# Eviction of the transposed int8 codes moved from VectorE to ScalarE, and a 128-row load cut into four column pieces

**Profiler page.** One profiled execution on the slowest core, in us unless ns is written; L12 is line 12 of the kernel. 1 busy time (PEld: TensorE's weight loads), 2 busy tenths in 40 slices (PEclk: granted clock), 3 DMA queues, 4 the chain that ended last, 5 costly groups with the idle time before them and its releaser, 6 DMA issues.

```text
span 2709.2 us, 32367 instructions; the slowest of 8 cores (2702.8 to 2709.2 us)
## 1 busy us (share of the span) xinstructions
PE 1827.8 (67%) x11296; PEld 1166.6 (43%) x11392; DVE 924.7 (34%) x2026; ACT 1012.9 (37%) x1605; POOL 603.7 (22%) x264
## 2 busy tenths in 40 slices
PE   0348766666778666667787666667876666678751
PEld 0126544444455444444554444445543444455420
DVE  1223333333333333333333333333333333333332
ACT  2133333444343334444333344443333444433333
POOL 0001222221122222221222222212222222122220
PEclk9999887788888878778887878788887877888875
DMA  4220000011000000001000000000000011100000
GB/s 147 63 38 9 16 24 32 32 32 32 32 9 31 24 32 32 32 32 32 20 20 25 31 32 32 32 32 21 19 32 24 32 32 32 32 29 12 24 16 31
DMA packets 28496, 83.87 MB, mean 31 GB/s; under 512 B 4272, under 2 KB 4272, under 8 KB 28336
## 3 DMA queue, kind: packets, MB, share of 16 engines
q1 hardware_dynamic: 19456, 47.73, 6.4%
q0 software_dynamic: 8880, 34.08, 3.1%
HBM read 48.24 MB, written 33.56 MB: 30 GB/s over the span
## 4 chain that ended last, share of the span: by engine, by line
PE 39%; ACT 23%; issue 16%; DVE 15%; POOL 3%; DMA 2%; DVEq 1%; ACTq 1%; SPq 0%; POOLq 0%
PE psm L407 26%; PE psm L453 8%; ACT big L556 4%; DVE big L571 4%; ACT big L634 3%; DVE stats L638 3%; ACT big L647 3%; POOL Ab L470 3%; ACT big L611 3%; ACT stats L490 2%; DVE big L615 2%; ACT big L515 1%; ACT big L369 1%; PE pstq L383 1%; ACT big L598 1%
## 5 line engine op out<-in xcount | busy, mean ns | idle before, releaser
L407 PE MATMUL psm<-wch,big 128*128 128x512 bf16 x1953 | 508.5, 400 | 13.9 <-issue 6.6
L542 PE MATMUL psm<-big,wbh 128*128 128x256 bf16 x4096 | 474.7, 273 | 2.1 <-DVE big L372 2.1
L542 PEld LDWEIGHTS psm<-big,wbh 128*128 128x128 bf16 x4096 | 401.4, 98 | 56.1 <-issue 2.5
L364 PE MATMUL pstx<-idf,big 128*128 128x128 f32 x512 | 135.3, 419 | 382.8 <-DMA big<-x 373.7
L462 ACT ACTIVATE Ab<-psm,zcol,stats 128x512 f32<-128x512 f32 x128 | 99.0, 774 | 667.0 <-PE psm L453 663.0
L407 PEld LDWEIGHTS psm<-wch,big 128*128 128x128 bf16 x2048 | 209.5, 103 | 263.1 <-issue 47.7
L470 POOL TENSOR_TENSOR Ab<-Ab,csbc 128x1024 f32<-128x1024 f32 x64 | 150.5, 2351 | 637.6 <-ACT Ab L462 637.6
L383 PE MATMUL pstq<-idb,big 128*128 128x128 bf16 x512 | 74.9, 301 | 314.5 <-DVE big L650 176.4
L364 PEld LDWEIGHTS pstx<-idf,big 128*128 128x128 f32 x512 | 95.2, 223 | 391.8 <-issue 391.6
L423 DVE SCALAR_TENSOR_TENSOR big<-psm,big 128x512 f32<-128x512 f32 x128 | 88.5, 692 | 513.2 <-PE psm L407 499.0
L453 PE MATMUL psm<-qrs,big 128*128 128x512 bf16 x1023 | 243.9, 381 | 6.1 <-ACT Ab L462 5.1
(11 more groups left out here) (72 smaller groups left out, 1838.5 us busy)
## 6 DMA issues: line engine op xcount, KB each, us to landing
y<-big POOLq DMA_DIRECT2D x32, 1024.0 KB, 7.0
big<-x SPq DMA_DIRECT2D x32, 512.0 KB, 3.5
big<-x SPq DMA_DIRECT2D x64, 256.0 KB, 5.3
big<-wbT SPq DMA_DIRECT2D x1, 4096.0 KB, 22.1
big<-wcT SPq DMA_DIRECT2D x1, 4096.0 KB, 16.8
big<-rhs SPq DMA_DIRECT2D x1, 4096.0 KB, 16.0
gbc<-gamma SPq DMA_DIRECT2D x1, 512.0 KB, 6.9
bbc<-beta SPq DMA_DIRECT2D x1, 512.0 KB, 7.6
```

The costliest lines, as they stand in the source:

```text
L364: items.append((lambda e, j=jj, i=ii, oo=o, b=bk, pp=p: e.transpose(pstx[b][:, oo * 128:(oo + 1) * 128], x_[pp][:, i * D + j * 128: i * D ...
L407: e.matmul(psm2[b][:, 0:512], hh[pp][:, kk * CT + ii * 128: kk * CT + (ii + 1) * 128], ww[:, kk * D + nn * 512: kk * D + (nn + 1) * 512], ...
L542: st=(idx == 0), sp=(idx == nmm - 1): e.matmul(psm1[b][:, oo * CT:(oo + 1) * CT], w[:, kk * D + jj * 128: kk * D + (jj + 1) * 128], xx[pp] ...
```

**Old kernel.**

| | before |
|---|---|
| median of the runs, us | 2711.96 (2711.51 to 2712.41) |
| profiled execution, us | 2711.07 |
| its span, slowest core, us | 2709.2 |
| spans of the 8 cores, us | 2702.8 to 2709.2 |
| granted TensorE clock, mean | 0.84 |
| busy PE / ACT / DVE / POOL | 67% / 37% / 34% / 22% |
| chain that ended last: PE / ACT / issue / DVE / POOL / DMA | 39% / 23% / 16% / 15% / 3% / 2% |

**Reference program.**

```python
# layer 0, x: (8, 8192, 1024) f32
lam = sigmoid(log_lambda_raw)
values = (1.0 - lam) * (x @ Wb.T + bb)
h = linear_recurrence(lam, values)             # h[t] = lam * h[t-1] + values[t]
z = layernorm(h @ Wc.T + bc + x) * gamma + beta
x = layernorm(x + z)
# int8 matmul
lhs_scale = max(abs(x).max(-1), 1e-12) / 127   # rhs_scale likewise, by column
q_lhs = clip(round(x / lhs_scale), -127, 127)
ffn = (q_lhs @ q_rhs) * lhs_scale * rhs_scale
return layernorm(x + ffn)
```

**Modification.** The copy of four transposed code blocks from `pstq` to `qT` is done by ScalarE instead of VectorE, at the same place in the program's order. The load of the second x tile of a chunk, two pieces of 512 columns, becomes four pieces of 256 columns, each with a name of its own for the waits; all that reads or writes a half now names both of its pieces.

```diff
@@ x_load
-                    for sn, d0 in (("a", 0), ("b", 512)):
+                    for sn, d0 in (("a", 0), ("a2", 256), ("b", 512), ("b2", 768)):
                         P.step("sync", lambda e, t=c * CT + 128, pp=p, dd=d0:
                                e.dma_start(
-                            x_[pp][:, D + dd:D + dd + 512],
-                            bass.AP(xd, t * D + dd, [[D, 128], [1, 512]])),
+                            x_[pp][:, D + dd:D + dd + 256],
+                            bass.AP(xd, t * D + dd, [[D, 128], [1, 256]])),
                             writes=[f"x{p}t1{sn}"], dma=True)
@@ tx_pair
-            xk1 = f"x{p}t1a" if g < 2 else f"x{p}t1b"
+            xk1 = [f"x{p}t1a", f"x{p}t1a2"] if g < 2 else [f"x{p}t1b", f"x{p}t1b2"]
...
-                    [xk0 if ii == 0 else xk1, "idf"], [f"pstx{bk}"]))
+                    ([xk0] if ii == 0 else xk1) + ["idf"], [f"pstx{bk}"]))
@@ tq_pair
-            P.step("vector", lambda e, gg=g, pp=p: e.tensor_copy(
+            P.step("scalar", lambda e, gg=g, pp=p: e.copy(
                 qT[pp][:, 2 * gg * CT: 2 * (gg + 1) * CT], pstq[:, 0:512]),
                 reads=["pstq"], writes=[qTk])
```

More of the change, by code:

```diff
@@ L323, in build_nc @@
             reads=["csrowd"], writes=["csbc"], dma=True)
-        P.alias(["x0t0", "x0t1a", "x0t1b", "x1t0", "x1t1a", "x1t1b",
+        P.alias(["x0t0", "x0t1a", "x0t1a2", "x0t1b", "x0t1b2",
+                 "x1t0", "x1t1a", "x1t1a2", "x1t1b", "x1t1b2",
                  "vh0", "vh1"], ["wst"])
@@ L436, in mid_a @@
                     reads=([f"x{p}t0"] if i == 0 else
-                           [f"x{p}t1a", f"x{p}t1b"]) + ["ccbc"],
+                           [f"x{p}t1a", f"x{p}t1a2", f"x{p}t1b",
+                            f"x{p}t1b2"]) + ["ccbc"],
                     writes=[f"A{p}"])
@@ L443, in mid_a @@
                     reads=([f"x{p}t0"] if i == 0 else
-                           [f"x{p}t1a", f"x{p}t1b"]) + ["bbc"],
+                           [f"x{p}t1a", f"x{p}t1a2", f"x{p}t1b",
+                            f"x{p}t1b2"]) + ["bbc"],
                     writes=[f"x{p}t0"] if i == 0 else
-                           [f"x{p}t1a", f"x{p}t1b"])
+                           [f"x{p}t1a", f"x{p}t1a2", f"x{p}t1b", f"x{p}t1b2"])
         def mm3_group(c, i, n):
@@ L606, in p1b_i @@
             xk, Ak, Bk = (f"x{p}t0" if i == 0 else f"x{p}t1a"), f"A{p}", f"B{p}"
-            xk2 = None if i == 0 else f"x{p}t1b"
+            xk2 = [] if i == 0 else [f"x{p}t1a2", f"x{p}t1b", f"x{p}t1b2"]
             stk = f"stats{p}"
@@ L621, in p1b_i @@
                 x_[pp][:, ii * D:(ii + 1) * D], OP.mult, OP.add, accum_out=acc),
-                reads=[Ak, xk] + ([xk2] if xk2 else []), writes=[Ak, stk])
+                reads=[Ak, xk] + xk2, writes=[Ak, stk])
         def p2_i(c, i):
```

**After the run.** Change in run time: -1.8%.

| | before | after |
|---|---|---|
| median, us | 2712.45 (10 runs) | 2685.86 (11 runs) |
| undisturbed runs, us | 2711.51 to 2714.45 | 2656.55 to 2660.33 |
| ratio of after to before | | 0.9818, 95% interval 0.9788 to 0.9847 |
| granted TensorE clock, core 0, mean | 0.840 | 0.847 |
| busy ACT / DVE, slowest core | 37% / 34% | 40% / 33% |

A forecast was written before the change was run, and what follows sets the result against it. Between mm1 and the next mm2, the chain through ScalarE and VectorE was taken to bound the pass. Over 30 passes 1.0 us gives 30 us, 2682 us; with a little taken off, 2684 us, range 2668 to 2704.

The forecast's parts named there:

- The x load should bring nothing: Finer load of the second x tile: no gain, as code transposes wait for layernorm; x has over 4 us slack.
- The copy is on the path and worth 1.0 us per pass: Between first code transposes and second matmul: copy on ScalarE starts second code transposes 0.6 us earlier, second matmul 1.0 us earlier.
- The second matmul can't start before the subtraction on GpSimd ends, which limits the gain to 1.7 us: At the second matmul's start: not before L584 ends at 1523.07, so at most about 1.7 us gained per pass.
- ScalarE could be held up by copies that wait for their transposes, and the kernel end slower: In ScalarE's ordered list: a waiting copy delays the next L369; at 1 us per pass, 2742 us; over 2% slower, chance 0.03.
- The matmuls and the chain behind them shift as a whole, with a little taken off for matmuls that start earlier but not faster: Behind the second matmul's start: everything moves 1.0 us earlier per pass, 2682 us over 30 passes, set at 2684 us.
- the correction: On the whole kernel's sum: a little taken off the gain for matmuls starting earlier but not faster, 2682 to 2684 us.
- the first term: In the head before the second matmul: 1.0 us gained per pass, 30 us over 30 full passes.

**Why the prediction was right on the chain and wrong on the clock.**

The main cause of the measured gain is the copy's place. In the kernel before it stood in VectorE's list behind a 0.69 us subtraction, and held up the code transposes although its data were ready. Moved to ScalarE alone, with the load left as it was, it took the kernel from about 2714 to 2660.3 us, ratio 0.9802 (0.9788 to 0.9817), which covers the whole change.

*The x load should bring nothing.* Right. With the finer load alone the ratio was 1.0021 (0.9999 to 1.0043). The first transposes of x came 5.94 us after the first issue instead of 3.90 us, and still 3.2 us ahead of the step that waits for the layernorm.

*The copy is on the path and worth 1.0 us per pass.* Right, in size too. The head, from the first code transposes of a pass to its second matmul, fell from 9.07 to 8.06 us, mean of 29 passes. The second code transposes came 0.6 us sooner, as forecast, and the later rounds went at about 1.6 us. The cause is the place and not the engine: with the copy left on VectorE but put ahead of the subtraction the kernel took 2655.3 us.

*The second matmul can't start before the subtraction on GpSimd ends, which limits the gain to 1.7 us.* No run went past this bound: after the change the second matmul starts 0.4 us after that end. The 1.7 us is too much: it was counted from a row whose first matmul is missing, and from the real start, near 1524.5, 1.4 us were left. The gain of 1.0 us is a difference, so that error dropped out of it.

*ScalarE could be held up by copies that wait for their transposes, and the kernel end slower.* That did not occur. The evictions of x on ScalarE start at 1492.64, 1494.17, 1495.78 and 1497.38 us, a round of 1.5 to 1.6 us.

*The matmuls and the chain behind them shift as a whole, with a little taken off for matmuls that start earlier but not faster.* This step failed. It left a term out and gave the correction the wrong sign. The first 24 of the second matmul's instructions became faster: 5.50 us against 6.35 us, 0.85 us per pass or 25 us in all. The granted clock shows why. It is 0.50 all through the transposes, and over those matmuls it was 0.74 and 0.86 in the mean in two passes before, and 0.92 in one after. Where the clock was up from their start they took 5.02 us, so the half clock had cost 1.3 us per pass and now costs 0.5 us. The sum 1.01 + 0.85 = 1.86 us, over 29 passes 54 us, answers the 54 us between the undisturbed runs. The prediction had only the first term, hence 2684 us, and a range that ended at 2668 us against the 2663 us measured.

That the clock has such a price was tested apart from the copy. With the copy left in place and eight spare matmuls in TensorE's longest wait, the clock was 1.00 before the second matmul began, and the kernel took 2658.9 us. With two spare matmuls in the last short waits alone, the second matmul started as late as before (head of 9.02 us), its first 24 matmuls fell to 5.31 us, and the kernel took 2678.7 us. So matmuls put into TensorE's idle time ahead of the second matmul make the clock rise sooner. The Trainium skill, "TensorE: Matmul & The Clock Gate", Part 1, says that the default is the throttled state and that activity releases it; these runs agree, with 0.50 in the head and, in the pass read, 1.00 behind the eight matmuls.

That the moved copy raises the clock in the same way, with rounds that stand closer together (waits of at most 0.17 us ahead of the last two code transposes, where one of 0.54 us stood), fits but is not shown, since the spare work was plain matmuls and the rounds are transposes. It can't be all of it either. In the kernel before, two passes with the same waits in the head took 3.56 and 2.47 us for the first eight matmuls. Of the first 24 matmuls, the fastest pass of one core took 5.54 us before and 5.16 us after, 0.38 us less; the rest of the 0.85 us is that 17 of 30 passes took over 6.5 us before, and one of 30 after. Why so many passes were late before, and so few are now, no run here settles. The Trainium skill, "TensorE: Matmul & The Clock Gate", Part 4: PE-mode transpose, sets transposes apart: it says that the full clock does not engage for transposes, which do not count as TensorE being busy in the same way. The traces agree in part: the head after the change holds only transposes and stayed at 0.50, but behind the eight matmuls, in the pass read, the same transposes ran at 1.00.

What sets the exact moment of the rise thus stays open. It does not move one to one with the pass: with the copy on VectorE ahead of the subtraction the head was 0.21 us shorter than after the change, and 0.13 us of it came back in slower first 24 matmuls.

**What to carry to other kernels.**

Where a small eviction gates TensorE, look at what stands ahead of it in its engine's list; moving it by one step, or to an engine that is idle there, was worth 1.0 to 1.2 us of the head per pass here. Cost a wait of TensorE by the granted clock behind it too: the half clock after an idle head cost 1.3 us per pass, more than the wait that was removed. Before summing from a timeline row, compare its count with the other groups: x7 where there are eight matmuls put mm2's start 0.4 us late.

**What was not expected of the hardware.**

Eight matmuls whose product nothing uses made the kernel 2% faster (ratio 0.9798), because the work behind them ran at 2.4 instead of 1.2 GHz: four f32 transposes in 0.63 us instead of 1.06, 24 matmuls in 5.02 us instead of 6.35. And a step of 0.42 us put between two dependent small steps on VectorE lengthened that chain by only 0.14 us.
